# A gated cross-attention layer: loading the first group's strips mirrored, and expanding the strips in five portions

### What is the reference?

```python
def xattn(v, k, bias, x1, x2, num_heads):        # B=8, H=32, 8 heads, L=512
    kv = vr[:, :, :, None, :] * x2r[:, :, None, :, :]
    y = irfft(rfft(kv, n=2 * L) * rfft(k, n=2 * L)[None, :, None, None, :], n=2 * L)[..., :L]
    y = y + kv * skip
    return einsum('bhijl,bhil->bhjl', y, x1r)
x = x + tanh(g_xattn) * xattn(layernorm(x), k, bias, ctx, ctx, 8)
x = x + tanh(g_ffn) * moe(layernorm(x), router_w, gate_w, up_w, down_w)
```

### What was edited?

- Group 0's strips are no longer expanded in DRAM. They are read from `kparts` with a partition step of +1 into buffer 1 (each strip then has its partitions in mirrored order), multiplied by a mirror matrix `flip` on TensorE into the four banks, and copied into buffer 0 by ScalarE (two) and VectorE (two).
- The other groups' strips are expanded in five portions: group 1 and groups 2 to 3 in the prelude, then three portions of four groups, issued by ScalarE at the end of its stages 0, 1 and 2. All portions are issued by ScalarE. Four stages instead of two stand ahead of the loop, so that the loads of groups 1 to 4 wait for their own portion; those in the loop wait for the last one.
- In the prelude `k_lo` is computed ahead of the normalisations, the tanh of the gates is moved behind the first `kv_hi`, and the first `kv_lo` is computed by VectorE instead of GpSimd. The loads of the first `cT` and the second `cK` are issued before those of `skip_b` and `router`.

```diff
--- before.py
+++ after.py
@@ -81,6 +81,7 @@
     ident = put("ident", [P, P])
     ones = put("ones", [P, P])
     upper = put("upper", [P, P])
+    flip = put("flip", [P, P], f32r)
     e_minus = put("e_minus", [P, E])
     iota_e = put("iota_e", [P, E])
     bounds = put("bounds", [P, G])
@@ -202,8 +203,11 @@
         log_bank = pairs[1][:, 512:512 + E]
 
         s_const = sem("s_const")
-        STRIP_PARTS = [range(1), range(1, 4), range(4, G)]
+        STRIP_PARTS = [range(1, 2), range(2, 4), range(4, 8), range(8, 12), range(12, G)]
         s_strip = [sem(f"s_strip{n}") for n in range(len(STRIP_PARTS))]
+        s_rev = sem("s_rev")
+        s_flip = sem("s_flip")
+        s_unrev = sem("s_unrev")
         s_kin = sem("s_kin")
         s_khalf = sem("s_khalf")
         s_kpart = sem("s_kpart")
@@ -259,9 +263,9 @@
         def stages(eng, body):
 
 
-            body(0, 0, 0)
-            body(1, 1, 0)
-            with eng.Fori(1, G // 2 - 1) as pair:
+            for g in range(4):
+                body(g, g % 2, g // 2)
+            with eng.Fori(2, G // 2 - 1) as pair:
                 body(2 * pair, 0, pair)
                 body(2 * pair + 1, 1, pair)
             body(G - 2, 0, G // 2 - 1)
@@ -338,6 +342,8 @@
 
                 def load_t(g, u):
                     wait(eng, s_y, g * 2 * LB - 2 * LB)
+                    if isinstance(g, int) and g == 1:
+                        eng.wait_ge(s_flip, 4)
                     part = len(STRIP_PARTS) - 1
                     if isinstance(g, int):
                         part = [n for n, groups in enumerate(STRIP_PARTS) if g in groups][0]
@@ -352,9 +358,10 @@
                 def stage(g, u, n):
                     if known(g, lambda g: g < G - 2):
                         load_x(g + 2, u, n)
-                    if known(g, lambda g: g < G - 1):
+                    if known(g, lambda g: 0 < g < G - 1):
                         load_cK(g + 1, 1 - u)
-                    load_cT(g, u)
+                    if known(g, lambda g: g > 0):
+                        load_cT(g, u)
                     if known(g, lambda g: g < G - 1):
                         load_t(g + 1, 1 - u)
                     if known(g, lambda g: g >= 2):
@@ -379,10 +386,13 @@
                 eng.dma_start(kparts[:, 0, P:KPAD], k_hi[:, :].bitcast(f32)).then_inc(s_kout, 16)
                 eng.wait_ge(s_kpart, 1)
                 eng.dma_start(kparts[:, 1, P:KPAD], k_lo[:, :].bitcast(f32)).then_inc(s_kout, 16)
+                eng.wait_ge(s_kout, 48)
+                eng.dma_start(strip[:, 1, :, :].bitcast(f32), bass.AP(kparts, 1, [[1, P], [KPAD, 4], [1, L]]))\
+                   .then_inc(s_rev, 16)
+                load_cT(0, 0)
+                load_cK(1, 1)
                 eng.dma_start(skip_b[:, :], bass.AP(skip.tensor, 0, [[0, P], [1, G * 2 * J]])).then_inc(s_small, 16)
                 eng.dma_start(router[:, :, :], router_w.rearrange("(b p) e -> p b e", p=P)).then_inc(s_small, 16)
-                make_strips(eng, 0)
-                load_t(0, 0)
                 eng.wait_ge(s_const, 2)
                 stages(eng, stage)
                 for g in (G - 2, G - 1):
@@ -401,6 +411,9 @@
                 nc.gpsimd.affine_select(out=ident[:, :], in_=ident[:, :], compare_op=ALU.not_equal, fill=1.0,
                                         base=0, pattern=[[-1, P]], channel_multiplier=1).then_inc(s_const, 1)
 
+                nc.gpsimd.affine_select(out=flip[:, :], in_=fill[:, 0:P], compare_op=ALU.not_equal, fill=1.0,
+                                        base=1 - P, pattern=[[1, P]], channel_multiplier=1).then_inc(s_const, 1)
+
                 nc.gpsimd.affine_select(out=upper[:, :], in_=ones[:, :], compare_op=ALU.is_gt, fill=0.0,
                                         base=0, pattern=[[1, P]], channel_multiplier=-1).then_inc(s_const, 1)
                 for t, base0, step in ((e_minus, 1 - E, 1), (iota_e, 0, 1), (bounds, 0, P), (iota_t, 0, 1)):
@@ -425,6 +438,8 @@
                     h = 2 * g + hh
                     eng.wait_ge(s_khi, h + 1)
                     wait(eng, s_y, (h - 3) * LB)
+                    if isinstance(g, int) and h == 1:
+                        eng.wait_ge(s_klo, 1)
                     nc.gpsimd.tensor_tensor(kv_lo[:, u, hh, :], kv[:, hh, :], kv_hi[:, u, hh, :].bitcast(f32),
                                             ALU.subtract).then_inc(s_klo, 1)
 
@@ -457,7 +472,8 @@
                         if isinstance(g, int) and g == 0 and hh == 0:
                             eng.wait_ge(s_small, 32)
                         skip_first(g, u, hh)
-                        kv_low(g, u, hh)
+                        if not isinstance(g, int) or g > 0 or hh > 0:
+                            kv_low(g, u, hh)
 
                 def stage(g, u, n):
                     if known(g, lambda g: g >= 1):
@@ -540,21 +556,26 @@
                         norm2(g - 1, 1 - u)
                     if before:
                         xn2_out(g - 1, 1 - u)
-
-                k_high()
+                    if isinstance(g, int) and g < len(STRIP_PARTS) - 2:
+                        make_strips(act, g + 2)
+
                 act.dma_start(tanh_x[:, :], bass.AP(g_xattn.tensor, 0, [[0, P], [1, 1]])).then_inc(s_gates, 16)
                 act.dma_start(tanh_f[:, :], bass.AP(g_ffn.tensor, 0, [[0, P], [1, 1]])).then_inc(s_gates, 16)
+                k_high()
+                root1(0)
+                norm1(0, 0)
+                for part in range(2):
+                    make_strips(act, part)
+                root1(1)
+                norm1(1, 1)
+                kv_high(0, 0, 0)
+                for n in range(2):
+                    act.wait_ge(s_flip, n + 1)
+                    nc.scalar.activation(strip[:, 0, n, :], y_bank[n][:, :], ACT.Copy).then_inc(s_unrev, 1)
+                kv_high(0, 0, 1)
                 act.wait_ge(s_gates, 32)
                 nc.scalar.activation(tanh_x[:, :], tanh_x[:, :], ACT.Tanh).then_inc(s_tanh, 1)
                 nc.scalar.activation(tanh_f[:, :], tanh_f[:, :], ACT.Tanh).then_inc(s_tanh, 1)
-                root1(0)
-                norm1(0, 0)
-                root1(1)
-                norm1(1, 1)
-                kv_high(0, 0, 0)
-                make_strips(act, 1)
-                make_strips(act, 2)
-                kv_high(0, 0, 1)
                 stages(act, stage)
                 xn2T_out(G - 2)
                 logits_out(G - 2)
@@ -687,10 +708,16 @@
                     product(g, u, n, 1, 2)
                     product(g, u, n, 1, 3)
 
+                k_low()
                 ln1(0, 0, 0)
                 ln1(1, 1, 0)
-                k_low()
                 outer(0, 0, 0, 0)
+                for n in range(2, 4):
+                    dve.wait_ge(s_flip, n + 1)
+                    nc.vector.tensor_copy(strip[:, 0, n, :], y_bank[n][:, :]).then_inc(s_unrev, 1)
+                dve.wait_ge(s_khi, 1)
+                nc.vector.tensor_tensor(kv_lo[:, 0, 0, :], kv[:, 0, :], kv_hi[:, 0, 0, :].bitcast(f32), ALU.subtract)\
+                    .then_inc(s_klo, 1)
                 outer(0, 0, 0, 1)
                 dve.wait_ge(s_tanh, 2)
                 stages(dve, stage)
@@ -718,8 +745,10 @@
                     for lb in blocks:
                         if lb == 0:
                             pe.wait_ge(s_klo, h + 1)
-                            if hh == 0:
-                                pe.wait_ge(s_t[u], 16 * (n + 1))
+                            if hh == 0 and isinstance(g, int) and g == 0:
+                                pe.wait_ge(s_unrev, 4)
+                            elif hh == 0:
+                                pe.wait_ge(s_t[u], 16 * (n + u))
                         wait(pe, s_p, (h - 1) * LB + lb + 1)
                         for mb in range(lb + 1):
                             d = lb - mb
@@ -770,8 +799,12 @@
                     if before:
                         x2_in(g - 1, 1 - u)
 
-                pe.wait_ge(s_const, 6)
+                pe.wait_ge(s_const, 7)
                 v_in(0)
+                pe.wait_ge(s_rev, 16)
+                for n in range(4):
+                    nc.tensor.matmul(y_bank[n][:, :], flip[:, :], strip[:, 1, n, :], start=True, stop=True)\
+                        .then_inc(s_flip, 1)
                 v_in(1)
                 stages(pe, stage)
                 logits_of(G - 2)
```

### What does the profiler show before the change?

The page is one execution under the profiler, slowest core; times in us unless marked ns, Lnnn a source line. Parts: engine busy times, 40 slices in busy tenths (PEclk is TensorE's granted clock), DMA queues, the critical chain, the costliest instruction groups (busy, mean ns, idle before and its releaser), DMA issues.

```text
span 766.9 us, 10964 instructions
## 1 busy us (share of the span) xinstructions
PE 663.7 (87%) x3136; PEld 540.8 (71%) x3137; DVE 511.0 (67%) x660; ACT 237.6 (31%) x332; POOL 562.5 (73%) x359
## 2 busy tenths in 40 slices
PE   1058988999999999986839998999999999999973
PEld 0046867878888888865727876888888878888863
DVE  4037767888888888766619994959999955551400
ACT  3002323433443443314212331333333333333330
POOL 3309878999999999920836895778888887776862
PEclk9999898999999999996977998999999999999996
DMA  3999475565555554403876663736666654441110
GB/s 101 298 353 333 166 222 150 162 181 169 167 155 150 150 155 164 148 19 120 253 177 234 226 220 134 233 114 221 214 223 217 206 197 150 138 148 44 40 53 6
DMA packets 58464, 130.64 MB, mean 170 GB/s; under 512 B 5933, under 2 KB 6125, under 8 KB 58449
## 3 DMA queue, kind: packets, MB, share of 16 engines
q1 hardware_dynamic: 43108, 96.87, 39.9%
q10 hardware_dynamic: 11020, 20.99, 8.6%
q0 software_dynamic: 4320, 12.60, 5.7%
HBM read 111.11 MB, written 37.67 MB: 194 GB/s over the span
## 4 chain that ended last, share of the span: by engine, by line
PE 37%; DVE 7%; issue 3%; POOL 3%; DMA 3%; ACT 0%; DVEq 0%; POOLq 0%; ACTq 0%
PE pair L1181 22%; PE bank L1194 13%; DMA sorted_x<-xn_all,pos 2%; POOL sorted_x L921 2%; PE bank L1214 2%; DVE up L1007 1%; DVE gate L1007 1%; DVE down_hi L1007 1%; PE bank L1170 1%; DVE down_lo L1010 1%; DVE up L1010 1%; DVE gate L1010 1%; DMA raw<-down_w 1%; DVE select L860 0%; POOL ys L1115 0%
## 5 line engine op out<-in xcount | busy, mean ns | idle before, releaser
L727 PE MATMUL bank<-kv_hi,strip 128*128 128x512 f32 x640 | 215.8, 407 | 29.9 <-DMA strip<-strips 29.9
L727 PEld LDWEIGHTS bank<-kv_hi,strip 128*128 128x128 f32 x640 | 123.0, 192 | 59.8 <-issue 30.3
L428 POOL TENSOR_TENSOR kv_lo<-kv,kv_hi 128x2048 fp32r<-128x2048 f32 x32 | 148.3, 4636 | 20.0 <-ACT kv_hi L507 20.0
L624 DVE TENSOR_TENSOR prod<-bank,cT 128x512 f32<-128x512 f32 x128 | 85.1, 683 | 73.1 <-DMA cT<-ctx_cols 43.0
L727 PE MATMUL bank<-kv_lo,strip 128*128 128x512 f32 x320 | 129.2, 404 | 0.0
L507 ACT ACTIVATE kv_hi<-kv 128x2048 fp32r<-128x2048 f32 x32 | 61.4, 1917 | 158.2 <-DVE kv L609 119.4
L1181 PE MATMUL pair<-gate,xT_hi 128*128 x304 | 100.3, 412 | 5.6 <-DVE xT_lo L1016 3.3
L1181 PE MATMUL pair<-up,xT_hi 128*128 x304 | 95.6, 396 | 0.0
L1007 DVE CAST down_hi<-raw 128x1024 fp32r<-128x1024 f32 x32 | 33.2, 1036 | 67.7 <-PE bank L1194 47.1
L609 DVE TENSOR_TENSOR kv<-pair,cK 128x2048 f32<-128x2048 f32 x32 | 72.8, 2278 | 0.0
L1194 PE MATMUL bank<-down_hi,hT_hi 128*128 128x512 f32 x152 | 63.7, 419 | 9.4 <-POOL hT_lo L1142 5.7
(11 more groups left out here) (147 smaller groups left out, 1108.6 us busy)
## 6 DMA issues: line engine op xcount, KB each, us to landing
strip<-strips SPq DMA_DIRECT2D x16, 1024.0 KB, 5.7
raw<-gate_w SPq DMA_DIRECT2D x32, 512.0 KB, 3.9
raw<-up_w SPq DMA_DIRECT2D x32, 512.0 KB, 4.4
raw<-down_w SPq DMA_DIRECT2D x32, 512.0 KB, 3.8
strips<-kparts ACTq DMA_DIRECT2D x1, 12288.0 KB, 80.8
sorted_x<-fill SPq DMA_DIRECT2D x14, 513.0 KB, 5.5
xs<-sorted_x ACTq DMA_DIRECT2D x20, 256.5 KB, 2.9
x_in<-x_rows SPq DMA_DIRECT2D x16, 256.0 KB, 5.1
```

The costliest lines, as they stand in the source:

```text
L428: nc.gpsimd.tensor_tensor(kv_lo[:, u, hh, :], kv[:, hh, :], kv_hi[:, u, hh, :].bitcast(f32), ALU.subtract).then_inc(s_klo, 1)
L624: nc.vector.tensor_tensor(dst[:, :, :, hh * J:(hh + 1) * J], y_bank[lb][:, :].rearrange("p (b i j) -> p b i j", i=J, j=J), c, ALU.mult).th ...
L727: last = nc.tensor.matmul(y_bank[lb][:, :], strip[:, u, 2 * hh + t, d * P:(d + 1) * P], v[:, u, hh, mb * COL:(mb + 1) * COL], start=(mb == ...
```

### How fast was the old version?

| | |
|---|---|
| runs, us | 768.62, 772.52, 772.63 (median 772.52) |
| profiled execution, us | 768.65 |
| its span, us | 766.9 |
| busy: PE, GpSimd, VectorE, ScalarE | 87%, 73%, 67%, 31% |
| mean granted TensorE clock | 0.953 of full speed |
| first convolution product starts at | 47.09 us |
| last convolution product starts at | 336.6 us |

### What did the forecast say?

Until 47 us a chain of DMAs, not an engine, was taken to bound the kernel; 21 us from the earlier first convolution plus 2 us in the stages gave 749 us, 740 to 760 in 8 of 10.

### Faster or slower?

The edit saved 2.4% of the run time.

| | before | after |
|---|---|---|
| median, us | 770.57 (4 runs) | 751.01 (750.33 to 754.14, 4 runs) |
| ratio | | 0.9759, 95% interval 0.9729 to 0.9789 |
| profiled execution, its span, us | 768.65, 766.9 | 754.14, 752.4 |
| first convolution product, us | 47.09 | 28.01 |
| last convolution product, us | 336.6 | 315.4 |

The start of the convolutions moved by 19.1 us, their end by 21.2 us, the medians by 19.6 us. The two profiled executions are only 14.5 us apart. From the last convolution product to the first product with sorted rows in the expert half the one before took 63.5 us and the one after 67.8 us: TensorE's wait for those rows was 10.7 us in the one and 16.7 us in the other, and over the seven profiled executions of this study it took between these two. The rest of the expert half was 2.4 us longer.

A forecast was written before the change was run, and what follows sets the result against it.

The forecast's parts named there:

- one of two passes through memory: Group 0's strips before the first convolution: the 21 us DRAM expansion goes, and one load straight from kparts remains.
- the load's price: Mirrored load of group 0's strips: starts near 7.3 us, takes 12.8 us as under contention, lands near 20 us.
- the flips, the copies and the low part: After the mirrored load: four flips (0.77 us each at most), two copies (0.6 each), low part (2.24): about 6 us.
- the start is worth its microseconds: First convolution near 26 us instead of 47; all 21 us lie on the path, since later stages run as a chain.
- some 2 us more in the stages: Stages 0 to 3: 2 us more gain, because loads queue behind less with the expansion in portions.
- The way to the other side: Mirrored load lands at 34 us, waiting for the last portion stalls stage 4 by 10 us or more: 776 us; slower 0.03.

### Why was the prediction right in its time, and wrong in the steps to it?

**The main cause of the gain.** The kernel fell from 770.6 to 751.0 us because the first convolution started at 28.0 us instead of 47.1, and most of that came from the mirrored load. With the mirror taken out and the rest of the change kept, the first convolution started at 41.9 us and the time was 767.8 us, ratio to before 0.9944 (0.9884 to 1.0004). With the mirror and the order kept and the pacing taken out, it started at 27.9 us and took 751.9 us. With k_lo's early subtraction alone it started at 40.6 us and took 762.7 us, ratio 0.989 (0.985 to 0.993). So 13.9 of the 19.1 us hang on the mirrored load; the mirrored load behind a late store of k_lo was not run.

**What the mirror really saves.** The prediction counted it as one of two passes through memory. It is more than that: the pass that went was slow for its shape. The expansion of 1 MB has four strips as its slowest dimension. With no other DMA beside it, it showed a DMA share of 0.26 at 91 to 96 GB/s, and in that kernel it took 15.9 us; beside 3 MB it took 22 us. The mirrored load has 128 partitions there, showed a share of 0.99 to 1.00 and landed in 6.1 us. Cut in two at partition 124, the same load fell to a share of 0.24 to 0.26, took 21.5 us with an expansion beside it, and the ratio to before rose from 0.9759 to 0.9839. The order on VectorE helps this way too, by letting the store of k_lo go at 5.1 us instead of 11.6.

**The step that failed first: the load's price.** The prediction took 12.8 us for the mirrored load, the time of a load under contention, so that it would land near 20 us. It landed at 13.4, in 6.1 us, near the 5.5 to 5.7 us that are the least and the median of such loads. It had 3 MB of expansion beside it, but those had hardly begun: up to 13.4 us ScalarE's queue had moved 0.02 MB and SyncE's 1.25 MB. Why the expansion came so late was not isolated.

**The step that was left out: ScalarE's issue.** The prediction hung the flips, the copies and the low part behind the load, about 6 us, and came to 26 us. That part was short by itself: where the load did stand at the head of the chain (the portions issued by SyncE, or the load cut in two), it was 8.3 us from the first flip to the first convolution, since VectorE's second kv and TensorE's intake of group 1 stand in it too. But the actual chain hung on ScalarE: its issue of a 2 MB expansion right behind a 1 MB one held it until 17.76 us, between the two normalisations. Such an issue, 12.40 us for two, stood in the trace of before and had no term in the sum:

```profile
13.77 12.40 ACTq L297 DMA_DIRECT2D strips<-kparts  x2
```

With the two issues moved to SyncE, the square root of group 1 ran at 8.1 us instead of 17.8, the first convolution started at 21.6 us, and the time was 744.5 us, ratio 0.9656 (0.9622 to 0.9691). A load that came 7 us sooner than thought and a chain about 9 us longer nearly cancelled; that is why 749 us was so near to 751, and it was luck.

**The step that held: the start is worth its microseconds.** The prediction said that all of the gain at the start lies on the path, with some 2 us more in the stages. From the first to the last convolution product it took 289.5 us before and 287.4 us after; with the portions issued by SyncE 288.1, with the load cut 287.3, without the pacing 291.2, with k_lo first alone 286.0. So a start gained is an end gained, to some 4 us either way. The kernel without the mirror took 294.9 us in its trace, the slowest of its four executions, where one product of VectorE took 7.31 us instead of 2.1 and TensorE's wait for it was 5.2 us longer than before. That the 2 us come from the pacing, because loads queue behind less, is not shown: without the pacing the time was the same within its interval, and in stage 3 VectorE's wait for its load of cT was 7.95 us after and 6.58 us before, TensorE's wait behind it 6.18 and 5.00 us.

**The way to the other side.** The prediction feared a mirrored load that lands at 34 us, and a loop that waits for the last portion. The first did not come about; with the load cut in two, at a quarter of the DMA share, it landed at 28.5 us, and even then the ratio to before was 0.9839 (0.9797 to 0.9882). Nor did the wait for the last portion decide anything. In the kernel after, the first load that waits for it, group 5's, went at 106.6 us, and the one behind stage 4 only at 124.0. In the kernel without pacing group 3's strips, which had to wait for all portions, were loaded from 78.0 us on, and stage 2 ended at 87.9.

### What carries over to other kernels?

Before a transfer is priced by its bytes, look at the DMA share while it runs alone: at a share near a quarter, look at its outermost dimension (4 and 124 gave 0.24 to 0.26 here, 128 gave 0.99 to 1.00); a shape with 128 partitions outermost can be worth more than the pass it saves. A DMA issue costs its engine time as well; look in the rows of the queues for issues that last microseconds, and put those on an engine that has nothing to do. And add up a new chain engine by engine, since a load that comes sooner only hands the start to the next one in line.

### What did the runs show of the hardware that was not expected?

- A DMA issued right behind a large one could hold the issuing engine. In the kernel after, the tile view of the DRAM strips has five issues by ScalarE (shortest, median, longest in ns):

```profile
L301 ACTq DMA_DIRECT2D strips<-kparts x5: 549/610/9167, 7.3 to 80.5; - x5
```

  The one of 9.2 us is the second; the three of 4 MB each, issued 17 us or more after the one before, took 0.55 to 0.61 us. With these portions on SyncE the second one took 5.9 us. The size of the held DMA does not decide it: in the kernel without the mirror the issue of cT (256 KB) right behind the 1 MB expansion held SyncE for 7.8 us, and with the load cut in two the piece of 32 KB right behind that of 124 partitions held it for 5.8 us; right behind the whole mirrored load the issue of cT took 0.51 us. What exactly holds an issue was not isolated. The Trainium skill, page "DMA: Bandwidth & Descriptors", section "Issuing engines are not separate DMA queues", calls the time that issuing costs "usually small relative to the DMA itself"; here moving it to another engine took the ratio from 0.9759 to 0.9656, so the measurement decides.
- A 4 MB expansion took hardly longer than one of 1 MB: 22.7 to 25.8 us for the three portions of 4 MB in the kernel after, whose slowest dimension is 16, against 15.9 to 22 us for 1 MB with a slowest dimension of 4. The traffic beside them differed.
